# Transformer stack on one core: the residual held with tokens on partitions

## What was changed

The residual `x` and the context rows now lie with tokens on partitions (two halves of 128 tokens, 128 features along the free axis), so they are loaded and stored as they are. A norm is `bn_stats` and `bn_aggr` on VectorE for each half, Ln and Exp on ScalarE over two columns, one VectorE `tensor_scalar` for each half, two 128x128 transposes on TensorE, and an eviction by ScalarE that puts on scale and shift, one instruction for each of the four sequences where there are any. Branches without a gate are projected straight into token layout; the five branches with a gate (four of blocks 1 and 2, and block 0) are gated in feature layout and turned back by two transposes ahead of the residual add. Three biases are added to the residual by GpSimd. The residual has two buffers for each stream. The timetable's costs are set anew, and its rank gets an offset for each kind of piece.

```diff
-ACT_256, ACT_BIAS, ACT_SBUF, ACT_1024, ACT_VALUES, ACT_TABLE = 0.36, 0.45, 0.42, 0.96, 1.2, 1.3
-DVE_256, DVE_PTR, DVE_1024, DVE_MASK, DVE_SMALL = 0.36, 0.42, 1.16, 1.24, 0.2
-HOP, PE_HOP, LEAD = 0.07, 0.22, 12.0
+ACT_256, ACT_BIAS, ACT_SBUF, ACT_1024, ACT_VALUES, ACT_MODULATE, ACT_TABLE = 0.34, 0.43, 0.42, 0.95, 1.08, 1.0, 1.3
+POOL_ADD = 0.8
+DVE_256, DVE_PTR, DVE_1024, DVE_MASK, DVE_SMALL, DVE_TWO, DVE_STATS, DVE_APPLY = 0.36, 0.42, 1.195, 1.24, 0.16, 0.95, 0.75, 0.42
+HOP, TO_PE_HOP, PE_HOP, LEAD = 0.07, 0.16, 0.24, 10
+ORDER = {
+    "in": -78, "c in": -85, "pen": -7, "rstd0": -38.5, "ap0": 76, "xn0": 81.5,
...
+    "loadc": 35.5,
+}
...
-        rank = {p.name: p.name[0] * LEAD - left[p.name] for p in pieces}
+        rank = {p.name: p.name[0] * LEAD - left[p.name] + ORDER.get(p.name[1], 0.0) for p in pieces}
...
-                self.rows = own("rows", [128, 2, TT, D])
-                self.x, self.cT = own("x", [128, T]), own("cT", [128, T])
+                self.x = own(f"x{n // NS % 2}_", [128, TT, D])
+                self.ctx, self.cT = own("ctx", [128, TT, D]), own("cT", [128, T])
+                self.stats, self.mv, self.rstd = own("stats", [128, 2, TT, 6]), own("mv", [128, 2, TT, 2]), own("rstd", [128, 2, TT])
...
+        def pe_token_product(pe, name, pairs):
+            b = claim(pe, name)
+            for t in range(TT):
+                for i, (m, w) in enumerate(pairs):
+                    ins = pe.matmul(b[:, t * 128:(t + 1) * 128], m[:, t * 128:(t + 1) * 128], w, start=(i == 0), stop=(i == len(pairs) - 1))
+            ins.then_inc(*tick("pe", ("mm", name)))
+        def pe_turn_back(pe, name, src):
+            b = claim(pe, name)
+            for t in range(TT):
+                ins = pe.transpose(b[:, t * 128:(t + 1) * 128], src[:, t * 128:(t + 1) * 128], ident)
             ins.then_inc(*tick("pe", ("mm", name)))
 
...
-        def act_square(act, G, tag):
-            act.wait_ge(*done("mm", (G.n, tag, "cen")))
-            act.activation(squares(G, tag)[0], tile((G.n, tag, "cen"))[:, 0:T], ACT.Square).then_inc(*tick("act", ("sq", G.n, tag)))
+        def norm_of(G, tag):
+            k, x, scratch = (1, G.ctx, 4) if tag == "2c" else (0, G.x, 12)
+            return x, G.stats[:, k], G.mv[:, k], G.rstd[:, k], G.wide[:, scratch, :].rearrange("p (t d) -> p t d", t=TT)
+        def dve_stats(dve, G, tag):
+            x, stats, mv, _, _ = norm_of(G, tag)
+            for t in range(TT):
+                dve.bn_stats(stats[:, t, :], x[:, t, :]).then_inc(*tick("dve", ("stats", G.n, tag, t)))
+            for t in range(TT):
+                dve.wait_ge(*done("stats", G.n, tag, t))
+                dve.bn_aggr(mv[:, t, :], stats[:, t, :]).then_inc(*tick("dve", *([("var", G.n, tag)] if t else [])))
 
         def act_rstd(act, G, tag, eps):
 
-            rstd = squares(G, tag)[1]
-            act.wait_ge(*done("mm", (G.n, tag, "var")))
-            act.activation(rstd, tile((G.n, tag, "var"))[:, 0:T], ACT.Ln, bias=konst[:, K_EPS + eps:K_EPS + eps + 1])\
-                .then_inc(*tick("act", ("free", (G.n, tag, "var")), ("ln", G.n, tag)))
+            _, _, mv, rstd, _ = norm_of(G, tag)
+            act.wait_ge(*done("var", G.n, tag))
+            act.activation(rstd, mv[:, :, 1], ACT.Ln, bias=konst[:, K_EPS + eps:K_EPS + eps + 1]).then_inc(*tick("act", ("ln", G.n, tag)))
             act.wait_ge(*done("ln", G.n, tag))
             act.activation(rstd, rstd, ACT.Exp, scale=-0.5).then_inc(*tick("act", ("rstd", G.n, tag)))
+        def dve_apply(dve, G, tag):
+            x, _, mv, rstd, out = norm_of(G, tag)
+            dve.wait_ge(*done("rstd", G.n, tag))
+            for t in range(TT):
+                dve.tensor_scalar(out[:, t, :], x[:, t, :], mv[:, t, 0:1], rstd[:, t:t + 1], ALU.subtract, ALU.mult)\
+                    .then_inc(*tick("dve", *([("normed", G.n, tag)] if t else [])))
+        def pe_turn_norm(pe, G, tag):
+            pe.wait_ge(*done("normed", G.n, tag))
+            b = claim(pe, (G.n, tag, "n"))
+            out = norm_of(G, tag)[4]
+            for t in range(TT):
+                ins = pe.transpose(b[:, t * 128:(t + 1) * 128], out[:, t, :], ident)
+            ins.then_inc(*tick("pe", ("mm", (G.n, tag, "n"))))
+        def act_modulate(act, G, tag, scale, shift, dst):
+            name = (G.n, tag, "n")
+            act.wait_ge(*done("mm", name))
+            for q in range(GB):
+                seq = G.n * GB + q
+                act.activation(dst[:, q * S:(q + 1) * S], tile(name)[:, q * S:(q + 1) * S], ACT.Identity,
+                               scale=table[:, scale, seq:seq + 1], bias=table[:, shift, seq:seq + 1])\
+                    .then_inc(*tick("act", *([("free", name), ("xn", G.n, tag)] if q == GB - 1 else [])))
+        def act_normed(act, G, tag, dst):
+            name = (G.n, tag, "n")
+            act.wait_ge(*done("mm", name))
+            if tag == "0":
+                act.activation(dst[:], tile(name)[:, 0:T], ACT.Identity, scale=col("L0_xcond_ln_gamma"), bias=col("L0_xcond_ln_beta"))\
+                    .then_inc(*tick("act", ("free", name), ("xn", G.n, tag)))
+            else:
+                act.activation(dst[:], tile(name)[:, 0:T], ACT.Copy).then_inc(*tick("act", ("free", name), ("xn", G.n, tag)))
 
...
-        def dve_scale(dve, G, tag, scale, dst):
-            cen = (G.n, tag, "cen")
-            dve.wait_ge(*done("sq", G.n, tag))
-            dve.tensor_tensor(seqs(dst[:]), seqs(tile(cen)[:, 0:T]), per_seq(G, scale), ALU.mult)\
-                .then_inc(*tick("dve", ("free", cen), ("scaled", G.n, tag)))
-        def dve_norm(dve, G, tag, shift, dst):
-            cen = (G.n, tag, "cen")
-            dve.wait_ge(*done("rstd", G.n, tag))
-            if shift is None:
-                dve.tensor_tensor(dst[:], tile(cen)[:, 0:T], squares(G, tag)[1], ALU.mult).then_inc(*tick("dve", ("free", cen), ("xn", G.n, tag)))
-                return
-            dve.wait_ge(*done("scaled", G.n, tag))
-            dve.tensor_tensor(dst[:], dst[:], G.rstd[:], ALU.mult).then_inc(*tick("dve", ("xn 1", G.n, tag)))
-            dve.wait_ge(*done("xn 1", G.n, tag))
-            dve.tensor_tensor(seqs(dst[:]), seqs(dst[:]), per_seq(G, shift), ALU.add).then_inc(*tick("dve", ("xn", G.n, tag)))
 
...
-        def dve_residual(dve, G, name, bias, gate, end):
-            name, x = (G.n, *name), G.x
+        def dve_gated(dve, G, name, bias, gate, end):
+            name = (G.n, *name)
             dve.wait_ge(*done("mm", name))
-            if gate is None and bias is None:
-                dve.tensor_tensor(x[:], tile(name)[:, 0:T], x[:], ALU.add).then_inc(*tick("dve", ("free", name), ("x", G.n, end)))
-            elif gate is None:
-                dve.scalar_tensor_tensor(x[:], tile(name)[:, 0:T], bias, x[:], ALU.add, ALU.add)\
-                    .then_inc(*tick("dve", ("free", name), ("x", G.n, end)))
-            else:
-                dve.scalar_tensor_tensor(seqs(G.tmp[:, 3, :]), seqs(tile(name)[:, 0:T]), bias, gate, ALU.add, ALU.mult)\
-                    .then_inc(*tick("dve", ("free", name), ("gated", G.n, end)))
-                dve.wait_ge(*done("gated", G.n, end))
-                dve.tensor_tensor(x[:], x[:], G.tmp[:, 3, :], ALU.add).then_inc(*tick("dve", ("x", G.n, end)))
-        def dve_norm0(dve, G):
-            cen = (G.n, "0", "cen")
-            dve.wait_ge(*done("rstd", G.n, "0"))
-            dve.scalar_tensor_tensor(G.xn[:], tile(cen)[:, 0:T], col("L0_xcond_ln_gamma"), G.rstd[:], ALU.mult, ALU.mult)\
-                .then_inc(*tick("dve", ("free", cen), ("xn 1", G.n, "0")))
-            dve.wait_ge(*done("xn 1", G.n, "0"))
-            dve.tensor_scalar(G.xn[:], G.xn[:], col("L0_xcond_ln_beta"), None, ALU.add).then_inc(*tick("dve", ("xn", G.n, "0")))
+            dve.scalar_tensor_tensor(seqs(G.tmp[:, 3, :]), seqs(tile(name)[:, 0:T]), bias, gate, ALU.add, ALU.mult)\
+                .then_inc(*tick("dve", ("free", name), ("gated", G.n, end)))
+        def pool_bias(pool, G, which, ready, end):
+            pool.wait_ge(*done(*ready))
+            pool.tensor_tensor(G.x[:], G.x[:], bias_tok[:, which:which + 1, :].broadcast_to((128, TT, D)), ALU.add).then_inc(*tick("pool", ("biased", G.n, end)))
+        def dve_residual(dve, G, name, biased, end):
+            name = (G.n, *name)
+            if biased:
+                dve.wait_ge(*done("biased", G.n, end))
+            dve.wait_ge(*done("mm", name))
+            dve.tensor_tensor(G.x[:], tile(name)[:, 0:T].rearrange("p (t d) -> p t d", t=TT), G.x[:], ALU.add)\
+                .then_inc(*tick("dve", ("free", name), ("x", G.n, end)))
 
...
-        def norm(G, tag, before, ready, scale, shift, dst, eps, src):
-            cen, var = (tag, "cen"), (tag, "var")
-            put_product(G, "cen" + tag, cen, PE_MM, [(center, src[:])], before, wait=[ready])
-            put(G, "sq" + tag, "act", ACT_256, lambda act: act_square(act, G, tag), "cen" + tag)
```

(145 more changed lines are left out.)

51 lines of the change are left out of this document (25 added, 26 removed), and 34 rows, old and new, of the table ORDER.

## What the kernel has to compute

```python
def _ln(x):
    m = jnp.mean(x, axis=-1, keepdims=True)
    v = jnp.mean((x - m) ** 2, axis=-1, keepdims=True)
    return (x - m) / jnp.sqrt(v + EPS)
...
# block 0: routed experts with a gate
nx = _layer_norm(x, ln_gamma, ln_beta)
...
x = x + g * (routed @ out_w + out_b)
# block 1 (block 2 has the same form, and normalizes the context as well)
xm1 = _ln(x) * (1 + scale_sa) + shift_sa
...
x = x + gate_sa * sa
xn2 = _ln(x)
...
x = x + ca
xm3 = _ln(x) * (1 + scale_ff) + shift_ff
h = jax.nn.gelu(xm3 @ fc1_w + fc1_b, approximate=False)
x = x + gate_ff * (h @ fc2_w + fc2_b)
# block 3: scale and shift at all three norms, no gates, rotary queries and keys
```

## The kernel as it stood

| | |
|---|---|
| time, median of 3 runs | 2806.82 us (2805.95 to 2817.15) |
| the profiled execution: its own time | 2816.98 us |
| the profiled execution: its span | 2815.2 us |
| TensorE (PE) busy | 2544.6 us, 90% of the span |
| VectorE (DVE) busy | 2204.7 us, 78% |
| ScalarE (ACT) busy | 1906.7 us, 68% |
| GpSimd (POOL) busy | 0.2 us |
| PE busy from 0 to 100 us | 59.77 us |
| PE busy from 1000 to 2000 us | 923.16 us, granted clock 0.98 |
| DVE busy from 1000 to 2000 us | 792.27 us |

### Profiler output for the unedited kernel

How to read it: one execution, slowest core, us unless ns; L and a number is a source line. 1 busy time by engine, 2 the same in 40 slices (tenths; PEclk the granted TensorE clock), 3 DMA queues, 4 the chain that set the end, 5 groups by cost and what they waited for, 6 DMA issues and landing times.

```text
span 2815.2 us, 76312 instructions
## 1 busy us (share of the span) xinstructions
PE 2544.6 (90%) x32150; PEld 1948.2 (69%) x32150; DVE 2204.7 (78%) x3752; ACT 1906.7 (68%) x3901; POOL 0.2 (0%) x4
## 2 busy tenths in 40 slices
PE   4989999999998999989999899989999898998997
PEld 3766777667766777667777667766777666776665
DVE  3788887788778887778877888777887778768785
ACT  2666667766676667767677666776667776777765
POOL 0000000000000000000000000000000000000000
PEclk9999999999999999999999999999999999999999
DMA  6100000000000000000000000000000000000000
GB/s 125 35 2 2 2 19 18 13 2 4 24 13 11 2 7 20 16 8 2 13 18 18 2 2 13 24 13 2 2 13 24 13 2 2 11 15 9 2 2 9
DMA packets 57963, 37.63 MB, mean 13 GB/s; under 512 B 20192, under 2 KB 52768, under 8 KB 57632
## 3 DMA queue, kind: packets, MB, share of 16 engines
q1 hardware_dynamic: 49120, 32.72, 4.1%
q10 hardware_dynamic: 8512, 0.03, 0.2%
HBM read 28.44 MB, written 4.29 MB: 12 GB/s over the span
## 4 chain that ended last, share of the span: by engine, by line
PE 59%; DVE 27%; ACT 8%; issue 3%; DMA 1%; DVEq 0%
PE pair L540 16%; PE pair L548 12%; PE pair L585 7%; DVE mx L731 7%; DVE wide L733 7%; PE pair L601 6%; PE pair L570 6%; PE pair L606 5%; PE pair L614 4%; DVE wide L727 3%; PE pair L555 2%; ACT vb L654 2%; ACT wide L661 2%; DVE xn L689 1%; DVE xn L691 1%
## 5 line engine op out<-in xcount | busy, mean ns | idle before, releaser
L585 PE MATMUL pair<-konst,wide 128*128 128x128 f32 x3072 | 404.5, 277 | 107.4 <-DVE wide L733 90.6
L661 ACT ACTIVATE wide<-pair 128x1024 f32<-128x1024 f32 x384 | 386.7, 1021 | 163.6 <-PE pair L585 162.3
L585 PEld LDWEIGHTS pair<-konst,wide 128*128 128x128 f32 x3072 | 347.6, 142 | 183.3 <-DVE wide L733 139.9
L731 DVE TENSOR_REDUCE mx<-pair 128x16 f32<-128x1024 f32 x320 | 389.3, 1216 | 49.3 <-PE pair L570 48.9
L733 DVE TENSOR_TENSOR wide<-pair,mx 128x1024 f32<-128x1024 f32 x320 | 391.8, 1224 | 10.9
L654 ACT ACTIVATE vb<-pair 64x128 f32<-64x128 f32 x768 | 207.6, 270 | 43.1 <-PE pair L555 26.5
L540 PE MATMUL pair<-wide,konst 128*128 128x256 f32 x704 | 218.4, 401 | 17.2 <-ACT wide L634 13.2
L570 PE MATMUL pair<-km,qT 32*64 32x256 f32 x6144 | 217.0, 390 | 17.6 <-DVE wide L733 7.1
L601 PEld LDWEIGHTS pair<-wide,vb 128*32 128x32 f32 x12288 | 183.9, 110 | 68.3 <-issue 29.0
L601 PE MATMUL pair<-wide,vb 128*32 128x64 f32 x12288 | 213.7, 221 | 11.0 <-ACT wide L661 9.2
L669 ACT ACTIVATE rec<-pair 128x256 f32<-128x256 f32 x192 | 73.7, 384 | 217.7 <-PE pair L606 217.3
(11 more groups left out here) (224 smaller groups left out, 4601.7 us busy)
## 6 DMA issues: line engine op xcount, KB each, us to landing
km<-probs_by_expert SPq DMA_DIRECT2D x32, 384.0 KB, 3.4
rows<-in_x_dram SPq DMA_DIRECT2D x32, 128.0 KB, 2.2
rows<-in_ctx_dram SPq DMA_DIRECT2D x32, 128.0 KB, 2.3
out_dram<-wide SPq DMA_DIRECT2D x32, 128.0 KB, 1.8
w0e<-in_L_xcond_e_w_dram SPq DMA_DIRECT2D x4, 384.0 KB, 5.7
w1fc<-in_L_xcond_fc_w_dram SPq DMA_DIRECT2D x2, 256.0 KB, 5.6
w2fc<-in_L_xcond_W_mlp_dram SPq DMA_DIRECT2D x2, 256.0 KB, 6.9
wide<-in_L_xcond_ffn_w_dram SPq DMA_DIRECT2D x2, 256.0 KB, 5.4
```

Of the source, the lines that this page charges most:

```text
L585: ins = pe.transpose(b[:, t:t + 128], G.ss[:, 2 * c + rr, a:a + 128], ident)
L661: act.activation(G.pT[:, :, 4 * c:4 * c + 4, :].rearrange("k p h q -> k p (h q)"), two_banks(name)[:].rearrange("k (p n) -> k p n", p=2), ...
L731: dve.tensor_reduce(top, heads(s), AX_X, ALU.max).then_inc(*tick("dve", ("max", G.n, tag, c)))
```

## A guess before measuring

The prediction took TensorE (busy 2544.6 of 2815.2 us) as the bound, then VectorE at 2320 to 2370 us: 2340 / 0.895 = 2615 us, less what the better order gives, 2600 us, 8 times in 10 between 2510 and 2700.

## On the chip

Change in run time: -4.5%.

The changed kernel takes 2686.11 us, the median of 4 runs (2680.23 to 2689.59), against 2810.71 us for the one before in the same comparison (2805.95 to 2817.15). The ratio is 0.9553, with a 95% interval of 0.9522 to 0.9584: 4.5% faster, some 125 us.

What follows compares the result with a forecast made beforehand.

Steps and rivals of the forecast that it cites:

- the lighter work: Across the engines: products and wide passes replaced, moving the limit from TensorE's 2545 us to VectorE's 2320 to 2370, giving 2615 us.
- the better order: In the timetable of pieces: takes the forecast time from 2615 us to 2600 us.
- The busiest engine sets the time, at about 90% of the span: Whole kernel: four streams fill most gaps, so the busiest engine's load divided by 0.895 gives the time.
- TensorE ends near 2230 us: TensorE, from 2544.6 us: loses about 442 of norm products and 17 of residual turning, gains 135 of transposes, perhaps 10 more.
- VectorE ends near 2320 us: VectorE, from 2204.7 us: loses 353 of wide passes, gains 470 of bn_stats, bn_aggr and scaling; 2370 if scaling costs 0.29.
- The limit moves to VectorE: Whole kernel: the limit goes from TensorE's 2545 us to VectorE's 2320 to 2370 us, the two engines almost level.
- ScalarE stays third: ScalarE, 1906.7 us before: trades a square and two wide passes for two tiny ones and up to four 64-wide evictions.

## Afterwards

### Why the prediction was right in its range and wrong in its cause

The forecast was 2600 us, between 2510 and 2700; 2686.11 us lies inside, near the upper end. The gain was 125 us where some 210 were forecast. That it lies inside is in part luck: the forecast gave some 195 us to the lighter work and 15 us to the better order, and the runs show far less for the first and far more for the second.

**The main cause of the measured gain is the order of the pieces, not the lighter work.** The order is set by the offset that each kind of piece gets in the timetable's rank. The old layout, with every product, square and wide pass of the kernel before, took 2689.55 us (ratio 0.9557) once it had offsets by kind of its own and the new costs and lead; the full change takes 2686.11 us (ratio 0.9553). With the offsets taken out of the changed kernel it took 2761.82 us, so 76 us of its 125 go with them. The new costs and lead alone, without offsets, made the old layout slower, 2936.18 us.

The two parts don't add. Between the kernels with offsets, the layout is worth 3 us, which the intervals don't tell from nothing. Without offsets it looks like 49 us against the order of before and 174 us against the order by the new costs; these differ by what an unsearched order happens to cost. Each layout had its own offsets, and neither table is known to be the best, so a better one for the new layout stays possible. The clock differs as well: TensorE was granted 0.996 of full speed on average in the old layout with offsets and 0.986 in the changed kernel. Over their spans that is short of full speed by 0.004 x 2685.8 = 11 us and 0.014 x 2687.8 = 38 us, so at a like clock the new layout could be ahead by up to some 30 us. This is an estimate; no run set the clock alike.

**"The busiest engine sets the time, at about 90% of the span": this step failed.** The forecast took VectorE as the busiest and divided its load by 0.895. VectorE ended at 2288.1 us, which by that rule gives 2557 us; it was busy 85% of the span, and TensorE 87%. The share is what the order moves: by the order alone TensorE went from 90% to 93% busy on the old layout. The kernel is a net of four streams on three engines, each run in a fixed order. The wait of TensorE for VectorE ahead of the transposes of the attention probabilities shows it: 90.6 us before, 101.4 with the new layout and no offsets, 65.7 with offsets, and on the old layout with the new costs 117.8 without offsets and 33.8 with them.

**"TensorE ends near 2230 us": wrong in size.** It is busy for 2343.2 us: 201.4 us less than before, where the forecast took off 315. Two terms are off. The transposes of the norms and gated branches come in pairs and cover 0.19 us each, 196 us together; the forecast took 135, from transposes that come in eights. And groups of instructions on one pipelined engine overlap, so what they cover can't be added or taken off. All groups of TensorE add up to 2994.8 us in the kernel before and to 2741.9 in the changed one, 252.9 less, and the 61 us of the transposes are what parts that from 315. The engine's busy time shows only 201.4 of the 252.9. Adding work shows the same: one needless product of 128x256 put into each of the 352 norms covered 224.8 us as a group and made TensorE busy for only 115.0 us more.

The Trainium skill states in "Perfetto Trace Analysis", section "Identifying the Most-Contended Engine", that the busy share of matmuls is not a good measure of how near the engine is to its roofline, because pipelined instructions look smaller in the trace, and names, beside the share of the peak rate, the busy share of the weight loads instead. The traces agree with the first part, with 115.0 us of busy time for products that cover 224.8. No run here tests the second: the weight loads stood at 69% before and after the change, and at 72% on the old layout with offsets.

**"VectorE ends near 2320 us": nearly right.** It is 2288.1 us; bn_stats, bn_aggr and the scaling cover 0.24, 0.15 and 0.30 us each against 0.29, 0.16 and 0.22 forecast. All groups of VectorE add up to 124 us more than before, against 117 forecast, but its busy time grew by only 83.4 us, since groups overlap on this engine too.

**"The limit moves to VectorE": wrong.** With one set of statistics and one scaling for both halves of each norm, VectorE had 134.9 us less and the kernel got only 20 us faster. One eviction in place of four in each scaled norm took 152.5 us off ScalarE and gave 35 us. The needless products, 115.0 us more for TensorE, cost 66 us. By the us of busy time that is 0.15, 0.23 and 0.57. All three edits also change how long a norm's chain is, so these are prices of the whole edit and not of the engine's load alone. No engine sets the time alone, and TensorE weighs most in these three runs.

**"ScalarE stays third": right, but it was not costed.** It ends at 1909.7 us, where it was. An eviction with scale and shift in four parts covers 4 x 0.32 = 1.28 us in each scaled norm, where one of 128x256 covers 0.56. Of the two parts of the new norm that a run made cheaper, this gave more: 35 us, with one sequence's scale and shift for all four.

### What to carry to other kernels

Where several streams share engines in a fixed order, time the old work in a searched order, and the new work in an unsearched one, before crediting a rewrite that came with a new order. Ask of every engine what a microsecond of its work is worth, by adding or taking a known amount, rather than dividing the busiest one by a guessed share. The busy time of a group on a pipelined engine is not what its removal takes off the engine's busy time; here the groups of TensorE and VectorE added up to more than the engines' busy time. When two orders are compared, compare their granted clocks too.

### What the runs showed of the hardware

- On ScalarE an Identity with scale and bias from SBUF columns took 408 ns over 128x64 and 560 ns over 128x256: four times the elements for 152 ns. The Trainium skill says in "Perfetto Trace Analysis", section "Optimizing Scalar/DVE Operations", that each instruction has an overhead of its own and that larger operations can raise throughput if the engine is saturated. The durations agree with the overhead; the 35 us that the wide evictions gave came from an engine that was busy 71% of the span.
- Ln with a bias column over 128x2 took 292 ns and Exp 203 ns, and a bn_aggr over six columns 173 ns. A norm's statistics are short of elements, and still cost about 1.3 us of VectorE and ScalarE, by the groups: 2 x (0.24 + 0.15) + 0.29 + 0.20.
- The same 32150 matmul records ran in spans of 2685.8, 2815.2 and 2936.1 us in three orders, with 2503.0, 2544.6 and 2571.2 us of busy time. The mean granted clock was 0.996, 0.984 and 0.979: it went with the order of the work. Over the spans, that is short of full speed by 11, 45 and 62 us (an estimate: the missing share times the span), which would account for most of the differences in busy time.
